# Four PSUM banks, a later residual add and weight splitting inside the pass: a change to one pass of a graph network on one Trainium2 core

## The chip, the cores and the metric

One core of a Trainium2 chip (trn2) runs the whole program in one launch. The metric is the device time of one execution in microseconds (us). A profile is one more execution, recorded by the hardware profiler. PE is TensorE, DVE VectorE, ACT ScalarE, POOL GpSimd, SP SyncE; each works through its own instruction stream in order and waits for the others by semaphores. "PEld" is the weight load of TensorE.

## The reference

Four graph layers, each followed by a residual add and a layer norm, on 10,000 nodes of 512 features with 5,000 edges. Only the second layer and the beginning of the third matter here:

```python
def rgcn_gate_layer(x, row, col, edge_type, basis, att, gate_w, root, bias):
    w = jnp.einsum('rb,bio->rio', att, basis)
    x_j = x[col]
    for r in range(NUM_RELATIONS):
        gate = jax.nn.sigmoid(x_j @ gate_w[r, :, 0])
        msgs.append(gate[:, None] * x_j @ w[r])
    msg = jnp.where((edge_type == 0)[:, None], msgs[0], msgs[1])
    agg = jax.ops.segment_sum(msg, row, num_segments=x.shape[0])
    return agg + x @ root + bias
...
h = jax.nn.relu(rgcn_gate_layer(x, row, col, edge_type, basis1, ..., root1, bias1))
out = rgcn_gate_layer(h, row, col, edge_type, basis2, ..., root2, bias2)
...
x = _layernorm(x + _L1_gnn_ref(x, ...), axis=-1)
x = _layernorm(x + _L2_gnn_ref(x, ...), axis=-1)
```

The third layer (attention) gives a node that receives no edge only its output bias, so that its row of the third norm is the layer norm of x + b_ff.

## The kernel before

After a preparation the program runs ten **passes** (`PASSES`, each a loop over tiles of 128 rows): E1, N2, E2, N3 (the first layer and the first norm), E3 and E4 (gated messages of the two relational sublayers, 42 tiles of sorted edges each), **N5** (79 tiles of nodes), E5 (attention over the edges), E7 and N7 (last layer). Every engine has its own block that goes through the passes in this order; there is no barrier between passes, only the waits written there.

**What N5 does with a tile.** SP loads 128 rows of X.a1 into `xin` (`load`, issued at L1098). PE turns them by four 128x128 transposes into the PSUM tensor `pT` (`turn`, L1308). ACT writes relu of it, rounded to fp32r, as the high half `xT_hi` (`take_high`, L1492), and DVE the remainder `xT_lo` (`take_low`, L1698). ACT writes the bias into a bank of the PSUM tensor `pM` (`set_bank`, L1504), and PE adds 12 matmuls of 512 columns (`dense`: high x high, high x low, low x high for four blocks, L1320 to L1323). SP loads the residual, 128 rows of X.x1 into `res` (`load_residual`, L1109), DVE adds it to the bank into `y` (`add_sums`, L1843). DVE's `statistics` (L1784), `variance` (L1790) and `add_epsilon` (L1795), POOL's `inverse_std` (L1265), DVE's `shift` (L1801) and ACT's `norm_out` (L1583) make the normed tile in `outs`, which SP stores to X.x2 (`store`, L1118). A second norm for nodes without edges follows: POOL's `plain_sum` (L1272), ACT's `plain_square` (L1624), POOL's `plain_inverse` (L1279, L1282), DVE's `plain_scale` (L1835), SP's `store_plain` (L1124).

**What sets the order.** `pipelined(eng, n, (lag, stage), ...)` writes an engine's loop: in iteration j it runs, in the order listed, each stage for tile j - lag; the first iterations are written out, the rest is a hardware loop of four iterations. POOL's are all written out. In N5 before:

```python
pipelined(sp, n, (0, load), (3, load_residual), (8, store), (11, store_plain))
unrolled(n, (0, inverse_std), (3, plain_sum), (4, plain_inverse))          # POOL
pipelined(pe, n, (0, turn), (1, dense))
pipelined(act, n, (0, take_high), (0, set_bank), (5, norm_out), (6, plain_square))
pipelined(dve, n, (2, statistics), (0, take_low), (2, variance), (1, add_sums), (2, add_epsilon), (3, shift),
          (8, plain_scale))
```

`xin`, `res`, `outs`, `y`, `plain` and `plain_out` hold four tiles each, `pT`, `xT_hi` and `xT_lo` two. `pM` has six banks; dense products use two of them in turn (`step.c % 2`), so that `set_bank` of a tile waits for `add_sums` of the tile two before (`evacuated`).

**Weights.** Every 512x512 weight comes by a 1 MB load into one of two `staged` buffers (`load_weights`, L1023), and is split into a high half by ACT (`split_weights_high`, L1033) and a low half by DVE (`split_weights_low`, L1040). That is done ahead of the pass whose name it has in `WEIGHTS`. Ahead of N5 stand three: numbers 7, 8 and 9, the query, key and value weights that E5 will use. Number 9 can only be loaded when 7 is split; SP also loads 10 (after 8 is split) and 11 (after 9 is split) at the head of N5, ahead of all of N5's own loads. The weight that N5 itself uses (root2, number 6) is split ahead of E4.

**The borders of N5.** E4 ends with GpSimd's indirect DMAs that add messages to X.x1 (`scatter`, L1248), which is N5's residual. SP waits for E4's last scaled tile (`scaled`) and all of E4's gates (`gated`, since the gate weights lie in `res`) ahead of N5's loads, and for all of E4's scatters (`scattered`) ahead of the first residual, in its iteration 3. ACT waits for E4's last product and for all scatters ahead of its first `take_high`; PE waits for E4's last `evacuated`. E5's gathers (POOL, L1185) wait for N5's stores and for its last `plain_scale`.

Of the kernel before, what the change touches and what calls it, by code (L numbers as in the profile page):

```python
# [741 lines left out]

def pipelined(eng, n, *stages):

    lag = max(l for l, _ in stages)
    head = lag + 4 + (n - lag) % 4
    for j in range(head):
        for l, stage in stages:  # L750
            if j >= l:
                stage(Step(j - l))
    with eng.Fori(0, (n - head) // 4) as i:
        for s in range(4):
            for l, stage in stages:
                stage(Step(head + s - l, i))
    for j in range(n, n + lag):
        for l, stage in stages:
            if j - l < n:
                stage(Step(j - l))  # L760
# [76 lines left out]
def layers_block(nc, P, x, out, par, drams):  # L837
# [4 lines left out]
    with ctx:  # L842
# [162 lines left out]
        def weights_before(p):  # L1005
            return [(n, w) for n, w in enumerate(WEIGHTS) if w[0] == p]


        WEIGHTS_USED = {"E1": 0, "E2": 0, "N3": 3, "E3": 4, "E4": 6, "N5": 7, "E5": 10,
                        "E7": 12, "N7": 13}  # L1010

        def need_weights(pe, count):
            pe.wait_ge(w_low, count)

        def load_weights(sp, p):

            at = NAMES.index(p)
            upto = min(len(WEIGHTS), 2 + sum(NAMES.index(w[0]) <= at for w in WEIGHTS))
            done = 0 if not at else min(len(WEIGHTS), 2 + sum(NAMES.index(w[0]) < at for w in WEIGHTS))
            for n in range(done, upto):  # L1020
                if n >= 2:
                    sp.wait_ge(w_low, n - 1)
                sp.dma_start(staging(n), WEIGHTS[n][2]).then_inc(w_loaded[n % 2], 16)  # L1023

        def split_weights_high(act, p):
            for n, (_, place, _, k, width, after) in weights_before(p):
                act.wait_ge(w_loaded[n % 2], 16 * (n // 2 + 1))
                if after:
                    wait(act, (v_done if after == "value" else k_done).through("E5") if p == "E7" else product.through(after))
                if after == "N3":  # L1030
                    act.wait_ge(root_done, NODE_STEPS)
                src = staging(n)
                nc.scalar.activation(halves(place)[0][:, 0:k, 0:width], src, ACT.Copy).then_inc(w_high, 1)  # L1033

        def split_weights_low(dve, p):
            for n, (_, place, _, k, width, after) in weights_before(p):
                dve.wait_ge(w_high, n + 1)
                src = staging(n)
                hi, lo = halves(place)
                nc.vector.tensor_tensor(lo[:, 0:k, 0:width], src, hi[:, 0:k, 0:width].bitcast(F32), ALU.subtract)\  # L1040
                    .then_inc(w_low, 1)
# [14 lines left out]
        LOADS = {"N2": X.h, "N3": X.g, "N5": X.a1, "N7": X.x3}  # L1056

        STORE_LAG = {p: {"N5": 8, "N7": 9}.get(p, 7) for p in PASSES}
        WIDTH = {p: DH if p in ("E1", "N2", "E2") else DM for p in PASSES}
# [9 lines left out]
        def _(sp):  # L1069
            for p, n in PASSES.items():  # L1070
# [30 lines left out]
                def load_residual(step, p=p):  # L1101

                    s = res_in.slot(p, step)
                    if p == "N5" and step.c == 0 and step.i is None:
                        wait_all(sp, scattered.through("E4"))
                    if step.c >= 4:
                        wait(sp, RES_USED[p].free(p, step, 4))
                    source = {"N3": x, "N5": X.x1, "N7": X.x3}[p]
                    sp.dma_start(res[:, s, :], node_rows(source, step)).then_inc(res_in.sem(p, step), 16)  # L1109
# [32 lines left out]
                elif p in RESIDUAL:  # L1142
                    q = before(p, RESIDUAL)
                    if q:
                        wait(sp, RES_USED[q].through(q))
                    if p == "N5":
                        wait(sp, gated.through("E4"))
                    if p == "N3":
                        pipelined(sp, n, (0, load), (0, load_residual), (7, store), (10, store_root))
                    elif p == "N5":  # L1150
                        pipelined(sp, n, (0, load), (3, load_residual), (8, store), (11, store_plain))
                    else:
                        pipelined(sp, n, (0, load), (RESIDUAL[p], load_residual), (STORE_LAG[p], store))
# [17 lines left out]
        def _(pool):  # L1171
# [19 lines left out]
            for p, n in PASSES.items():  # L1191
# [102 lines left out]
                elif p == "N3":  # L1294
                    unrolled(n, (0, gathers), (4, inverse_norm), (6, inverse_std))
                elif p == "N5":
                    unrolled(n, (0, inverse_std), (3, plain_sum), (4, plain_inverse))
                elif p == "N7":
                    unrolled(n, (0, gathers), (5, inverse_std))
# [3 lines left out]
        def _(pe):  # L1303
# [23 lines left out]
            for p, n in PASSES.items():  # L1327
# [3 lines left out]
                if q:  # L1331
                    wait(pe, PT_USED[q].through(q))
                    wait(pe, evacuated.through(q))
                if p in ("E3", "E4"):
# [29 lines left out]
                def dense(step, p=p):  # L1364
# [10 lines left out]
                    else:  # L1375
                        high_w, low_w = weights_at(PLACE[p], DM)
                    multiply(pM[:, s2, :], xT_hi[:, s2, :], xT_lo[:, s2, :], high_w, low_w,
                             2 if p == "N3" else 4, DM, not preset).then_inc(product.sem, 1)
# [97 lines left out]
        def _(act):  # L1476
# [3 lines left out]
            for p, n in PASSES.items():  # L1480
                split_weights_high(act, p)
                if p in DENSE:
                    wait(act, product.through(before(p, TRANSPOSED)))
# [18 lines left out]
                def set_bank(step, p=p):  # L1502
                    wait(act, evacuated.free(p, step, 2))
                    nc.scalar.activation(pM[:, step.c % 2, :], (bias2 if p == "N5" else b3)[:, :], ACT.Copy).then_inc(bank_set.sem, 1)  # L1504

# [63 lines left out]
                def norm_out(step, p=p):  # L1569
# [9 lines left out]
                    if p == "N3" and step.c >= 4:  # L1579
                        act.wait_ge(x1_turned, step.number(-3))  # L1580
                    if p == "N5" and step.c >= 4:
                        wait(act, plain_made.free(p, step, 4))
# [77 lines left out]
                elif p == "N5":  # L1660
                    wait_all(act, scattered.through("E4"))
                    pipelined(act, n, (0, take_high), (0, set_bank), (5, norm_out), (6, plain_square))
                elif p == "E5":
# [16 lines left out]
        def _(dve):  # L1680
            for p, n in PASSES.items():
# [156 lines left out]
                def add_sums(step, p=p):  # L1838
# [3 lines left out]
                    wait(dve, finished.free(p, step, 4))  # L1842
                    nc.vector.tensor_tensor(y[:, step.c % 4, :], pM[:, step.c % 2, :], res[:, res_in.slot(p, step), :],  # L1843
                                            ALU.add).then_inc(evacuated.sem, 1)
# [121 lines left out]
                elif p == "N5":  # L1966
# [4 lines left out]
                    nc.vector.tensor_scalar(centred_bias, bff[:, :], bias_mean[:, 0:1], None, ALU.subtract).then_inc(plain_bias, 1)  # L1971
                    pipelined(dve, n, (2, statistics), (0, take_low), (2, variance), (1, add_sums), (2, add_epsilon), (3, shift),
                              (8, plain_scale))
                elif p == "E5":
# [80 lines left out]
```

## Time and profile before

| what | value |
|---|---|
| time, median of 3 runs | 2718.24 us (2717.99 to 2719.78) |
| profiled execution | 2730.85 us, its span 2729.1 us |
| mean granted clock of TensorE | 0.899 of full speed |
| busy in the span | PE 2257.7 us (83%), DVE 1836.8 (67%), ACT 1339.4 (49%), POOL 1217.0 (45%) |
| moved by DMA | 505.82 MB, mean 185 GB/s |

The span runs from the first to the last instruction. "Busy" is the union of an engine's instructions, so a matmul that waits in TensorE's own pipeline counts. The slices and windows give the granted clock (1.00 is 2.4 GHz, 0.50 is 1.2 GHz) and "DMA share", the mean busy share of the core's 16 DMA engines. All times in the rows below are us from the start of the span.

### The profile page before, as it was taken

The page shows a single profiled execution, that of the slowest core. Times are in us where ns is not written, and L with a number is a line of the kernel's source. Part 1 is how long each engine was busy: PE and PEld are TensorE (multiplying, and loading weights), DVE is VectorE, ACT ScalarE, POOL GpSimd, SP SyncE. Part 2 cuts the span into 40 slices and gives each one's busy share as a digit, 9 for nine tenths or more (in the row PEclk, how much of TensorE's full clock was granted, in tenths as well). Part 3 has the DMA queues.
Part 4 walks back from the last instruction along what each step waited for, and adds up shares of the span by engine and source line. Part 5 has one row for each costly group of instructions (what it writes and reads, how often), then busy time and mean ns, then how long its engine had stood idle before and what let it go on. Part 6 is the DMA issues. An engine that isn't in the chain of part 4 may idle for free. (4 is left out here: it accounts for less than half of the span.)

```text
span 2729.1 us, 46866 instructions
## 1 busy us (share of the span) xinstructions
PE 2257.7 (83%) x11365; PEld 1763.3 (65%) x11365; DVE 1836.8 (67%) x4379; ACT 1339.4 (49%) x2521; POOL 1217.0 (45%) x1411
## 2 busy tenths in 40 slices
PE   3677796601799999896996999599999996999997
PEld 2355464300478888685785777478888884777886
DVE  8338130577577777685884777567787786667887
ACT  0123233501467777654554777544454453336776
POOL 3001012576555554386773777712222222325665
PEclk7788898555599999898997999799999997999999
DMA  8998997676566666587786989712222221547887
GB/s 240 225 242 232 235 243 216 192 219 199 165 198 202 202 198 197 168 156 140 143 151 192 300 296 299 254 43 78 89 81 81 85 81 51 159 145 248 276 266 228
DMA packets 273874, 505.82 MB, mean 185 GB/s; under 512 B 39521, under 2 KB 102921, under 8 KB 265720
## 3 DMA queue, kind: packets, MB, share of 16 engines
q1 hardware_dynamic: 215832, 377.24, 45.7%
q0 software_dynamic: 53296, 121.90, 19.0%
q10 hardware_dynamic: 4656, 5.64, 0.8%
q8 instruction: 37, 0.61, 0.1%
q14 instruction: 53, 0.43, 0.1%
HBM read 348.42 MB, written 183.14 MB: 195 GB/s over the span
## 5 line engine op out<-in xcount | busy, mean ns | idle before, releaser
L1320 PE MATMUL pM<-w_hi,xT_hi 128*128 128x512 f32 (+1 forms) x1606 | 670.3, 417 | 20.6 <-DVE xT_lo L1698 12.6
L1323 PE MATMUL pM<-w_hi,xT_lo 128*128 128x512 f32 (+1 forms) x1606 | 636.6, 396 | 0.0
L1322 PE MATMUL pM<-w_lo,xT_hi 128*128 128x512 f32 (+1 forms) x1606 | 633.9, 395 | 0.0
L1320 PEld LDWEIGHTS pM<-w_hi,xT_hi 128*128 128x128 f32 x1606 | 306.2, 191 | 88.3 <-issue 21.3
L1323 PEld LDWEIGHTS pM<-w_hi,xT_lo 128*128 128x128 f32 x1606 | 305.5, 190 | 68.5
L1322 PEld LDWEIGHTS pM<-w_lo,xT_hi 128*128 128x128 f32 x1606 | 307.4, 191 | 52.7
L1265 POOL TENSOR_TENSOR rstd<-ve,half 128x1 f32<-128x1 f32 x277 | 199.0, 719 | 304.9 <-DVE ve L1795 304.6
L1185 POOL DMA_INDIRECT rows<-rows_r,last_D x237 | 257.8, 1088 | 116.6 <-issue 53.5
L1308 PE MATMUL pT<-ident,y 128*128 128x128 f32 x496 | 106.0, 332 | 214.4 <-ACT y L1541 213.1
L1308 PEld LDWEIGHTS pT<-ident,y 128*128 128x128 f32 x496 | 66.8, 164 | 253.5 <-issue 198.4
L1308 PE MATMUL pT<-ident,rows 128*128 128x128 f32 x1112 | 164.1, 277 | 70.1 <-DMA rows<-rows_x,receivers 26.4
L1492 ACT ACTIVATE xT_hi<-pT 128x512 fp32r<-128x512 f32 (+1 forms) x237 | 123.7, 522 | 195.9 <-PE pT L1308 195.8
L1308 PEld LDWEIGHTS pT<-ident,rows 128*128 128x128 f32 x1112 | 137.9, 144 | 97.8 <-issue 71.7
L485 POOL DMA_DIRECT2D rows_h<-low_bc x79 | 42.7, 541 | 346.7 <-ACT low_bc L456 346.7
L1583 ACT ACTIVATE rows<-y,nb,rstd 128x512 f32<-128x512 f32 x237 | 190.4, 804 | 2.1 <-DVE nb L1801 2.1
L1320 PE MATMUL pM<-w_hi,rT_hi 128*128 128x512 f32 x476 | 190.7, 401 | 0.0
L1323 PE MATMUL pM<-w_hi,rT_lo 128*128 128x512 f32 x476 | 186.4, 392 | 0.0
L1728 DVE TENSOR_TENSOR_SCAN scan<-same_run_D,scan,pT 128x128 f32<-128x128 f32 (+1 forms) x312 | 128.6, 464 | 85.2 <-PE pT L1308 82.2
L1322 PE MATMUL pM<-w_lo,rT_hi 128*128 128x512 f32 x476 | 185.9, 391 | 0.0
L1492 ACT ACTIVATE xT_hi<-scan 128x512 fp32r<-128x512 f32 x124 | 78.4, 632 | 200.1 <-PE pM L1323 167.0
L1784 DVE BATCH_NORM_STATS2 stats<-y 128x6 f32<-128x512 f32 x237 | 163.1, 688 | 0.2
L523 PE MATMUL ps_h<-W_sb,xT 128*128 128x256 f32 x632 | 157.7, 394 | 3.1 <-ACT low_bc L456 3.1
(354 smaller groups left out, 4895.4 us busy)
## 6 DMA issues: line engine op xcount, KB each, us to landing
bases<-in_L_gnn_basis_dram SPq DMA_DIRECT2D x64, 960.0 KB, 9.9
rows_x<-rows SPq DMA_DIRECT2D x237, 256.0 KB, 3.2
rows<-rows_x SPq DMA_DIRECT2D x237, 256.0 KB, 4.1
low_bc<-in_x_dram SPq DMA_DIRECT2D x79, 256.0 KB, 9.4
rows<-in_x_dram SPq DMA_DIRECT2D x79, 256.0 KB, 2.8
rows_a<-rows SPq DMA_DIRECT2D x79, 256.0 KB, 2.7
rows<-rows_a SPq DMA_DIRECT2D x79, 256.0 KB, 4.3
out_dram<-rows SPq DMA_DIRECT2D x79, 256.0 KB
```

Of the source, the lines that this page charges most:

```text
L485: pool.dma_start(rows_of(h_rows, c), h_tiles[:, c % 4, :]).then_inc(h_stored[c % 4], 16)
L523: last = nc.tensor.matmul(ps_h[:, 0:DH], xT[:, c % 2, k * 128:(k + 1) * 128], W1_sb[:, k, :], start=k == 0, stop=k == DM // 128 - 1)
L1185: pool.indirect_dma_start(out=tile[:, ring.slot(p, step), 0:width], out_offset=None, in_=source, in_offset=bass.IndirectOffsetOnAxis(ap=ta ...
L1265: nc.gpsimd.tensor_tensor(rstd[:, s:s + 1], ve[:, s:s + 1], half[:, 0:1], ALU.pow).then_inc(rstd_ready.sem, 1)
L1308: last = nc.tensor.transpose(pT[:, s, k * 128:(k + 1) * 128], tile[:, k * 128:(k + 1) * 128], P.ident[:, :])
L1320: nc.tensor.matmul(dst[:, 0:width], hi[:, at], high_w(k), start=begin and k == 0, stop=False, skip_group_check=not begin)
L1322: nc.tensor.matmul(dst[:, 0:width], hi[:, at], low_w(k), start=False, stop=False, skip_group_check=not begin)
L1323: last = nc.tensor.matmul(dst[:, 0:width], lo[:, at], high_w(k), start=False, stop=k == k_tiles - 1, skip_group_check=not begin)
L1492: nc.scalar.activation(xT_hi[:, s2, 0:width], source, ACT.Relu if p == "N5" else ACT.Copy).then_inc(high.sem, 1)
L1583: nc.scalar.activation(outs[:, stored.slot(p, step), :], y[:, s, :], ACT.Identity, scale=rstd[:, s:s + 1], bias=nb[:, s:s + 1]).then_inc(f ...
L1728: last = nc.vector.tensor_tensor_scan(scan[:, s2, k * 128:(k + 1) * 128], side.same_run[:, bass.ds(step.number(0, 128), 128)], pT[:, s2, k ...
L1784: nc.vector.bn_stats(stats[:, s, :], tile).then_inc(bn_done.sem, 1)
```

## The change

It touches only N5 and its two borders:

- `dense`, `set_bank` and `add_sums` use four banks of `pM` in N5. `set_bank` waits for `add_sums` of the tile four before; of the first four tiles, 0 and 1 wait for E4's last copies out of banks 0 and 1, and 2 and 3 for nothing.
- New lags: DVE adds the residual in iteration 3 after the tile's `take_low` (before: 1), and `take_low` is first in the list; all later stages move back with it (`norm_out` 6, `plain_square` 9, `plain_scale` 10, `store` 9, `store_plain` 14; POOL's `plain_sum` 2 and `plain_inverse` 5 behind `inverse_std`).
- Weights 7, 8 and 9 are split inside N5, in quarters of 128x512, one to an iteration: the high quarters on ACT in iterations 4 to 7, 8 to 11 and 20 to 23, the low ones on DVE four iterations later. SP loads 9, 10 and 11 in its iterations 16, 20 and 32. Nothing of this stands ahead of the pass any more.
- Waits: SP's for the gates moves from ahead of the loads to the first residual (iteration 3, behind four loads), where its wait for the scatters already is; ACT's for the scatters at the first `norm_out` (iteration 6). ACT's for E4's last product moves to the first high quarter, PE's for E4's last `evacuated` goes.

```diff
-def pipelined(eng, n, *stages):
+def pipelined(eng, n, *stages, least=0):
...
-    head = lag + 4 + (n - lag) % 4
+    head = max(lag + 4, least)
+    head += (n - head) % 4
...
+        SPLIT_FROM = {"N5": {7: 4, 8: 8, 9: 20}}
...
+        def split_piece_high(act, p, step):
+            for n, at in SPLIT_FROM[p].items():
+                if step.i is None and at <= step.c < at + 4:
+                    k = step.c - at
+                    if k == 0:
+                        act.wait_ge(w_loaded[n % 2], 16 * (n // 2 + 1))
+                        if p == "N5":
+                            wait(act, product.through("E4"))
+                    last = nc.scalar.activation(halves(WEIGHTS[n][1])[0][:, k, :], staging(n)[:, k, :], ACT.Copy)
+                    if k == 3:
+                        last.then_inc(w_high, 1)
+
+        def split_piece_low(dve, p, step):
+            for n, at in SPLIT_FROM[p].items():
+                if step.i is None and at + 4 <= step.c < at + 8:
+                    k = step.c - at - 4
+                    if k == 0:
+                        dve.wait_ge(w_high, n + 1)
+                    hi, lo = halves(WEIGHTS[n][1])
+                    last = nc.vector.tensor_tensor(lo[:, k, :], staging(n)[:, k, :], hi[:, k, :].bitcast(F32), ALU.subtract)
+                    if k == 3:
+                        last.then_inc(w_low, 1)
+
+        def load_next(sp, p, step):
+            for n, at in SPLIT_FROM[p].items():
+                if step.i is None and step.c == at + 12:
+                    sp.wait_ge(w_low, n + 1)
+                    sp.dma_start(staging(n + 2), WEIGHTS[n + 2][2]).then_inc(w_loaded[n % 2], 16)
...
+        BANKS = {p: 4 if p == "N5" else 2 for p in PASSES}
...
                     if p == "N5" and step.c == 0 and step.i is None:
+                        wait(sp, gated.through("E4"))
                         wait_all(sp, scattered.through("E4"))
...
-                        pipelined(sp, n, (0, load), (3, load_residual), (8, store), (11, store_plain))
+                        pipelined(sp, n, (0, load), (3, load_residual), (9, store), (14, store_plain),
+                                  (0, lambda step: load_next(sp, "N5", step)), least=33)
...
-                    unrolled(n, (0, inverse_std), (3, plain_sum), (4, plain_inverse))
+                    unrolled(n, (0, inverse_std), (2, plain_sum), (5, plain_inverse))
...
-                    wait(pe, evacuated.through(q))
+                    if p != "N5":
+                        wait(pe, evacuated.through(q))
...
-                if p in DENSE:
+                if p in DENSE and p != "N5":
                     wait(act, product.through(before(p, TRANSPOSED)))
...
-                    wait(act, evacuated.free(p, step, 2))
-                    nc.scalar.activation(pM[:, step.c % 2, :], (bias2 if p == "N5" else b3)[:, :], ACT.Copy).then_inc(bank_set.sem, 1)
+                    if p != "N5" or (step.i is None and step.c < 2):
+                        wait(act, evacuated.free(p, step, 2))
+                    elif step.c >= 4:
+                        wait(act, evacuated.free(p, step, 4))
+                    nc.scalar.activation(pM[:, step.c % BANKS[p], :], (bias2 if p == "N5" else b3)[:, :], ACT.Copy).then_inc(bank_set.sem, 1)
...
+                    if p == "N5" and step.c == 0 and step.i is None:
+                        wait_all(act, scattered.through("E4"))
                     if p == "N5" and step.c >= 4:
                         wait(act, plain_made.free(p, step, 4))
...
-                    wait_all(act, scattered.through("E4"))
-                    pipelined(act, n, (0, take_high), (0, set_bank), (5, norm_out), (6, plain_square))
+                    pipelined(act, n, (0, take_high), (0, set_bank), (6, norm_out), (9, plain_square),
+                              (0, lambda step: split_piece_high(act, "N5", step)), least=24)
...
-                    pipelined(dve, n, (2, statistics), (0, take_low), (2, variance), (1, add_sums), (2, add_epsilon), (3, shift),
-                              (8, plain_scale))
+                    pipelined(dve, n, (0, take_low), (4, statistics), (4, variance), (3, add_sums), (4, add_epsilon), (5, shift),
+                              (10, plain_scale), (0, lambda step: split_piece_low(dve, "N5", step)), least=28)
```

## Rows read from the trace of the kernel before

**Rows 1.** Windows: length; busy us (instructions) of PE, PEld, DVE, ACT, POOL; clock; DMA share; GB/s.

```profile
1485.00:1510.00 25.00, 25.00 (x127) 20.74 (x126) 18.66 (x53) 19.40 (x40) 20.00 (x30) 1.00 0.81 265
1510.00:1560.00 50.00, 47.65 (x233) 38.20 (x231) 35.40 (x100) 35.43 (x71) 38.65 (x57) 1.00 0.92 299
```

**Rows 2.** Waits in 1450 to 1760: who waited for whom, us in total, times, longest.

```profile
DVE y L1843 <- DMA rows<-rows_x: 65.8, 59, 2.3
...
PE pT L1308 <- DMA rows<-rows_a: 24.2, 1, 24.2
```

**Rows 3.** Timeline 1640 to 1648: start, duration, engine, line, operation [idle before].

```profile
1640.49 0.35 SPq L1124 DMA_DIRECT2D rows_x<-rows  x1
...
1641.55 0.40 SPq L1109 DMA_DIRECT2D rows<-rows_x  x1
...
1646.46 0.69 DVE L1843 TENSOR_TENSOR y<-pM,rows 128x512 f32<-128x512 f32 x1 [1.67 <-DMA rows<-rows_x]
...
1647.86 0.36 SPq L1124 DMA_DIRECT2D rows_x<-rows  x1
```

**Rows 4.** Timeline from the end of E4 to the first transposes of N5.

```profile
1427.45 0.72 ACT L1541 ACTIVATE y<-rows,g 128x512 f32<-128x512 f32 x1
...
1437.60 3.70 ACT L1033 ACTIVATE w_hi<-staged 128x2048 fp32r<-128x2048 f32 x2
...
1441.55 1.70 POOL L1248 DMA_INDIRECT rows_x<-rows,scatter_S  x1 [0.63 <-issue]
...
1450.63 1.91 ACT L1033 ACTIVATE w_hi<-staged 128x2048 fp32r<-128x2048 f32 x1 [9.33 <-DMA staged<-in_L_gnn_W_qkv_dram]
...
1455.51 2.16 SPq L1098 DMA_DIRECT2D rows<-rows_a  x4
...
1461.24 1.94 PE L1308 MATMUL pT<-ident,rows 128*128 128x128 f32 x8 [24.17 <-DMA rows<-rows_a]
```

**Rows 5.** Scatters, us to landing: E4's last one; both passes' min/median/max.

```profile
rows_x<-rows,scatter_S POOLq DMA_INDIRECT x1, 8.1
...
DMA to landing us min/median/max: 4.7/5.1/8.7
```

**Rows 6.** Timeline 1472 to 1500: transposes of N5's tiles 4 and 7.

```profile
1475.65 0.60 PE L1308 MATMUL pT<-ident,rows 128*128 128x128 f32 x4
...
1485.23 0.60 PE L1308 MATMUL pT<-ident,rows 128*128 128x128 f32 x4
```

**Rows 7.** DMA in 1500 to 1740: total; residual loads, KB, median us to landing.

```profile
DMA packets 39058, 71.16 MB, mean 297 GB/s; under 512 B 4333, under 2 KB 4333, under 8 KB 39053
...
rows<-rows_x SPq DMA_DIRECT2D x68, 256.0 KB, 4.2
```

**Rows 8.** The tile staged: duration ns min/median/max of the weight splits.

```profile
L1033 ACT ACTIVATE w_hi<-staged x13: 1056/1900/1909, 470.6 to 2311.8; 128x2048 fp32r<-128x2048 f32 x12, 128x1024 fp32r<-128x1024 f32 x1
L1040 DVE TENSOR_TENSOR w_lo<-staged,w_hi x13: 1226/2292/2293, 471.7 to 2314.1; 128x2048 fp32r<-128x2048 f32 x12, 128x1024 fp32r<-128x1024 f32 x1
```

**Rows 9.** Timeline: first and last of POOL's four instructions for one iteration.

```profile
1643.12 0.79 POOL L1265 TENSOR_TENSOR rstd<-ve,half 128x1 f32<-128x1 f32 x1 [0.24 <-DVE ve L1795]
...
1645.53 0.55 POOL L1282 TENSOR_TENSOR plain_rs<-plain_sq,half 128x1 f32<-128x1 f32 x1
```

**Rows 10.** Timeline at the end of N5: last add, a POOL sum beside a DVE scale, E5's first gather.

```profile
1739.80 0.69 DVE L1843 TENSOR_TENSOR y<-pM,rows 128x512 f32<-128x512 f32 x1 [0.38 <-PE pM L1323]
...
1748.87 1.26 POOL L1272 TENSOR_TENSOR rows<-rows,scan 128x512 f32<-128x512 f32 x1
1748.94 1.48 DVE L1835 TENSOR_SCALAR rows<-rows,plain_rs 128x512 f32<-128x512 f32 x1 [0.71 <-POOL plain_rs L1282]
...
1755.70 3.02 POOL L1185 DMA_INDIRECT rows<-rows_x,gather_D  x1 [1.46 <-DVE rows L1835]
```

**Rows 11.** The line L1835 (plain scale): duration ns min/median/max.

```profile
L1835 DVE TENSOR_SCALAR rows<-rows,plain_rs x79: 473/480/1479, 1492.6 to 1754.3; 128x512 f32<-128x512 f32 x79
```

**Rows 12.** Windows: one of N7, columns as in rows 1.

```profile
2519.00:2539.00 20.00, 20.00 (x101) 16.61 (x100) 17.65 (x44) 15.54 (x26) 12.43 (x14) 1.00 0.92 285
```

More of the change, by code:

```diff
@@ L1013, in need_weights @@
             pe.wait_ge(w_low, count)
+        def split_piece_high(act, p, step):
[24 more added lines that the diff above has]
+                    sp.dma_start(staging(n + 2), WEIGHTS[n + 2][2]).then_inc(w_loaded[n % 2], 16)
         def load_weights(sp, p):
+            if p in SPLIT_FROM:
+                return
             at = NAMES.index(p)
@@ L1025, in split_weights_high @@
         def split_weights_high(act, p):
+            if p in SPLIT_FROM:
+                return
             for n, (_, place, _, k, width, after) in weights_before(p):
@@ L1035, in split_weights_low @@
         def split_weights_low(dve, p):
+            if p in SPLIT_FROM:
+                return
             for n, (_, place, _, k, width, after) in weights_before(p):
@@ L1145, in _ @@
                         wait(sp, RES_USED[q].through(q))
-                    if p == "N5":
-                        wait(sp, gated.through("E4"))
                     if p == "N3":
@@ L1376, in dense @@
                         high_w, low_w = weights_at(PLACE[p], DM)
-                    multiply(pM[:, s2, :], xT_hi[:, s2, :], xT_lo[:, s2, :], high_w, low_w,
+                    multiply(pM[:, step.c % BANKS[p], :], xT_hi[:, s2, :], xT_lo[:, s2, :], high_w, low_w,
                              2 if p == "N3" else 4, DM, not preset).then_inc(product.sem, 1)
@@ L1842, in add_sums @@
                     wait(dve, finished.free(p, step, 4))
-                    nc.vector.tensor_tensor(y[:, step.c % 4, :], pM[:, step.c % 2, :], res[:, res_in.slot(p, step), :],
+                    nc.vector.tensor_tensor(y[:, step.c % 4, :], pM[:, step.c % BANKS[p], :], res[:, res_in.slot(p, step), :],
                                             ALU.add).then_inc(evacuated.sem, 1)
```

## The prediction
> **What bounds the kernel now.** I looked for the pass by the lines of its stages, then read three stretches: its beginning, its steady part and its end. The windows show that PE can run N5 without a pause: from 1485 to 1510 it is busy all 25.0 us. From 1510 on it is busy 47.65 of 50, and the DMA engines are busy 0.92 of the time at 299 GB/s [rows 1]. Undisturbed, a tile takes (1485.23 - 1475.65) / 3 = 3.19 us, which is PE's own work [rows 6]. From the transposes of tile 4 to the end of the last product, where the last add begins, it took 1739.80 - 1475.65 = 264.15 us [rows 6, 10] for 76 products (tiles 3 to 78) and their transposes: 3.48 us each.
>
> The list of waits says what makes the difference. DVE stands 65.8 us, 59 times, in front of the add, for a residual that has not landed [rows 2]. The timeline shows why it is late. SP issues the residual at 1641.55, right behind a plain store at 1640.49 that had waited for DVE's `plain_scale`; it is added at 1646.46, after a wait of 1.67 us; and the plain store of two iterations later goes out at 1647.86 [rows 3]. So a loop of two iterations runs through SP, one DMA and DVE: 1647.86 - 1640.49 = 7.37 us, 3.69 an iteration, where the mean is 3.48. It is bound by a landing of 4.2 us in the median [rows 7], hence by latency first. Everything behind the add on DVE, the next `take_low` first, is late with it, and so is PE.
>
> Ahead of the pass PE stands 24.17 us [rows 4]. The chain there is not the scatters but the weights: two splits on ACT at 1437.60, the load of weight 9 that ACT awaits for 9.33 us, its split at 1450.63, and only then, at 1455.51, four tile loads, with the first transposes at 1461.24 [rows 4].
>
> **The change, part by part.**
>
> *The beginning.* Nothing of the weights stands ahead of SP's loads now. E4's last scaled tile is ready at 1427.45 + 0.72 = 1428.17 [rows 4], so the four loads go out then; even at the 5.73 us from issue to first transposes seen now (1461.24 - 1455.51, [rows 4]) they are there before PE ends E4 (1461.24 - 24.17 = 1437.07). PE turns tiles 0 and 1, waits some 2 us for halves and bank, and makes products 0 to 2 and turn 3 at 3.19 us: until about 1448.5. Tile 4's load stands in SP's queue behind the first residual, which waits for E4's last scatter. That was issued at 1441.55 [rows 4] and took 8.1 us beside a 1 MB weight load that is gone from there; the median is 5.1 [rows 5]: landing 1446.7 to 1449.7. Then 0.8 us to issue (two DMAs of 0.4, [rows 3]) and 4.2 [rows 7] to 5.7 us to land: tile 4 is turned between 1451.7 and 1456.2. I take 1453, nearer the median since the weight load is gone, though the four tile loads now run beside the scatters. Against 1475.65: **-22.7 us** (-19.5 to -24).
>
> *The steady part.* The residual is added three iterations behind `take_low` and still issued about where it was, so it has four iterations, 12.8 us, for a landing of 4.2. The loop of rows 3 no longer closes within two iterations; four banks let PE run as far ahead. What is late next is PE itself or the DMA engines. PE: 76 x 3.19 = 242.4 us. DMA: four transfers of 256 KB (262,144 bytes) a tile. From the release of the residuals (1447.5) to the last product run 75 loads, 79 residuals, about 72 stores and 69 plain stores (by the new lags), 77.3 MB, and three weights, 3.1 MB: 80.5 MB. Now 299 GB/s go at a share of 0.92 [rows 1], 325 at a full one: 248 us, that is until 1695, against 1453 + 242 = 1695 for PE. The two limits coincide, and two streams that are both full don't hide each other's jitter, so I add 5.6 us and take 248 from tile 4's turn, 3.26 a tile: 264.15 - 248 = **-16 us** (-22 if PE alone decides).
>
> The Trainium skill, "DMA: Bandwidth & Descriptors", Specifications, gives about 358 GB/s of HBM for a core. By it, as an estimate, DMA would need 225 us and PE alone would decide, 6 us less than my sum; no window that I read holds such a rate, and the trace's 299 at 0.92 decides.
>
> *The quarters of the weights.* A high quarter costs ACT 1900 / 4 = 475 ns, a low one DVE 2292 / 4 = 573 ns [rows 8]. In 1510 to 1560 there are 233 / 16 = 14.6 tiles, hence per tile 2.42 us of DVE, 2.43 of ACT and 2.65 of POOL [rows 1]. With a quarter they come to 3.0 and 2.9, under 3.19, so PE covers them; without that cover the twelve quarters would cost 6.9 us of DVE. But POOL and DVE can stop each other. A `plain_scale` that started 0.07 us behind POOL's 1.26 us sum took 1.48 us [rows 10] where the median is 0.48 [rows 11]. A low quarter that meets the sum could wait as long: 0 to 12 x 1.28 = 15 us. In the order of the new list it comes right behind `plain_scale`, while POOL is still at `inverse_std` (0.79 us, [rows 9]), so mostly the sum will wait instead: **+1 us**.
>
> The Trainium skill, "SBUF — State Buffer", Who interferes with whom, says that a VectorE instruction with two SBUF inputs contends with a GpSimd instruction that reads SBUF, and that the second to start blocks fully. The low quarters have two such inputs, and they move from a place where POOL was idle to one where it works; this speaks against the change, and the rival below prices it.
>
> *The end.* From the last product to E5's first gather POOL drains 1755.70 - 1739.80 = 15.9 us [rows 10]. With the new lags POOL is behind by two more `inverse_std`, one more sum and three more `plain_inverse`: 2 x 0.55 + 1.28 + 3 x 0.83 = 4.9 us. But POOL now trails by more than its lags ask, so I take **+3 us** (0 to 5).
>
> *At nothing.* The longer written-out heads issue the same instructions. SP's waits for `w_low` ahead of weights 9 to 11 come due when DVE has finished them an iteration earlier. ACT's scatter wait sits at iteration 6, after they have landed. What is queued behind SP's wait at the first residual (load 4 and all later ones) is counted in the beginning.
>
> **Sum:** -22.7 - 16 + 1 + 3 = -34.7 us. The profiled execution (2730.85 us) becomes 2696; it stands 12.6 us above the median, so the median goes from 2718.24 to **2684 us**.
>
> **The rivals.**
>
> 1. *DMA keeps its present mean.* If 297 GB/s [rows 7] is all that this mix gives, 80.5 MB take 271 us, and the last product ends at 1718.5 instead of 1739.8: -21.3 + 1 + 3, about 2701 us. For it: a share already at 0.92. Against it: the loop of rows 3 explains the gaps, and 299 GB/s were moved with some room left. Chance 0.15.
> 2. *DVE and POOL lock each other.* POOL's four instructions take 1646.08 - 1643.12 = 2.96 us of each tile [rows 9], and `plain_scale` now has one iteration for that, not two. If the sum falls on `plain_scale`, each tile costs DVE 1.0 us more [rows 11]: 2.42 + 1.0 = 3.42 us a tile, close to now. Only the beginning is left: -22.7 - 4 + 1 + 3, 2695 us; if all twelve quarters wait for a sum besides, 2709. Against it: from 1485 to 1510 all ran together at 3.19. Chance 0.10.
> 3. *The border does not close.* Should the scatters, now beside four loads, land only as late as the first transposes now (1461), tile 4 is turned at 1466 and -10 is left of the beginning: 2696 us. Chance 0.04.
> 4. *Slower.* More transfers in flight at once lower what the DMA engines give; place: the four streams of N5; the point: 80.5 MB in 1735.8 - 1447.5 = 288 us, so below 279 GB/s. At 270 the last product ends at 1746 and the time is 2728 us. For it: a window of N7 moves 285 at the same 0.92 [rows 12], so the rate at a full share is not fixed. Against it: N5's own mix gives 299. Chance 0.03.
>
> **How the numbers follow.** The forecast has the remaining 0.68, with a range of its own from 2672 (beginning -24, PE alone -22, nothing lost at the end) to 2693. With rivals 1 to 3 the range goes up to 2704. Differences within 0.2% (5.4 us) are about what a measurement of this kernel can't tell from no change. All cases but the last are faster by more than that: faster 0.95, within 0.02, slower 0.03.
>
> **What would show it.** Right: PE's wait ahead of N5's first transposes falls from 24 to about 1 us, with a second one of some 3 to 7 us ahead of tile 4; the wait of the add for `rows_x` is all but gone from the list; transposes come every 3.2 to 3.3 us; DMA share 0.95 or more. Wrong: a spacing of 3.4 or more with the DMA share near 1 (rival 1) or with `plain_scale` near 1.4 us (rival 2); a PE gap beyond 10 us at tile 4 (rival 3); GB/s below 280 (rival 4); or E5's first gather 25 us behind the last product.

## The result and the profile after

The changed kernel takes **2685.47 us** (median of 4 runs, 2684.97 to 2686.54) against 2718.11 for the kernel before (median of 4, with one more run on the chip than shown above): ratio 0.9881, 95% interval 0.9864 to 0.9898. Its profiled execution took 2685.37 us, at the median; that of before was 12.7 us above its own median. Where most of these lie can be seen: the last matmuls of the preparation, long before the change, started 12.4 us earlier in the profile after. The matmul row of the tile `ps_h` (duration min/median/max, first and last start), first before, then after:

```profile
L523 PE MATMUL ps_h<-W_sb,xT x632: 379/379/635, 105.3 to 452.9; 128*128 128x256 f32 x158
```

```profile
L523 PE MATMUL ps_h<-W_sb,xT x632: 378/380/635, 103.2 to 440.5; 128*128 128x256 f32 x158
```

In the profiles of this study these last matmuls started between 440.5 and 452.9 us, whatever was changed in N5. So the two traces, and all runs below, are compared by the parts of N5, each measured from an event of the same trace.

**The beginning**, in the timeline of the changed kernel (start, duration, engine, line, operation; line numbers are those of the changed kernel). It answers to [rows 4]:

```profile
1424.76 0.40 PE L1365 MATMUL pM<-w_hi,xT_lo 128*128 x1
...
1424.99 1.04 PE L1350 MATMUL pT<-ident,rows 128*128 128x128 f32 x8
...
1432.78 1.55 POOL L1290 DMA_INDIRECT rows_x<-rows,scatter_S  x1 [0.65 <-issue]
...
1437.69 0.33 SPq L1152 DMA_DIRECT2D rows<-rows_x  x1
1438.07 0.43 SPq L1140 DMA_DIRECT2D rows<-rows_a  x1
...
1441.21 1.12 PE L1350 MATMUL pT<-ident,rows 128*128 128x128 f32 x4 [4.33 <-DMA rows<-rows_a]
...
1445.95 0.60 PE L1350 MATMUL pT<-ident,rows 128*128 128x128 f32 x4
```

N5's first transposes follow E4's last product (end 1424.76 + 0.40 = 1425.16) at once; the gap of 24 us is gone. E4's last scatter, issued at 1432.78, holds SP until 1437.69; the first residual goes out, tile 4's load behind it, and PE waits 4.33 us for that load. In the 5 us from 1441 the granted clock averages 0.66, so PE ran at 1.2 GHz for most of them, and tile 5 comes 4.74 us behind tile 4, not 3.19.

The four tile loads did hold up E4's scatters. Timeline, and landing of the scatters that POOL issued from 1415 to 1417 and from 1418 to 1419 (median of both passes 5.1, [rows 5]):

```profile
1416.27 1.76 SPq L1140 DMA_DIRECT2D rows<-rows_a  x4
...
1425.05 1.55 POOL L1290 DMA_INDIRECT rows_x<-rows,scatter_S  x1 [5.41 <-ACT rows L1598]
```

```profile
rows_x<-rows,scatter_S POOLq DMA_INDIRECT x1, 8.0
rows_x<-rows,scatter_S POOLq DMA_INDIRECT x1, 7.4
```

After these two slow scatters the next one is late, and the last is issued 1432.78 - 1425.16 = 7.6 us behind E4's last product; before it was 1441.55 - 1437.07 = 4.5 us.

**The steady part**, windows of the changed kernel (length; busy us and instructions of PE, PEld, DVE, ACT, POOL; clock; DMA share; GB/s), to be read beside [rows 1]:

```profile
1441.00:1446.00 5.00, 4.79 (x17) 3.96 (x18) 2.33 (x6) 1.63 (x3) 0.52 (x1) 0.66 1.02 346
1446.00:1500.00 54.00, 54.00 (x272) 44.89 (x271) 46.17 (x119) 42.59 (x84) 39.61 (x56) 1.00 0.87 301
1500.00:1550.00 50.00, 50.00 (x253) 41.51 (x252) 43.69 (x114) 39.37 (x83) 43.68 (x63) 1.00 1.02 368
...
1600.00:1650.00 50.00, 50.00 (x251) 41.50 (x250) 42.04 (x109) 38.56 (x79) 43.96 (x63) 1.00 0.97 328
```

PE is busy without a pause, where it was 47.65 of 50 before. DMA moves 328 GB/s, and 368 in the window in which weight 11 is loaded besides. In the list of waits (1420 to 1770) the add's wait for the residual is down from 65.8 us to one of 5.0, the wait for the first residual:

```profile
DVE y L1891 <- DMA rows<-rows_x: 5.0, 1, 5.0
```

**The end**, timeline: last product, last sum of POOL, E5's first gather and first transposes, to be read beside [rows 10]:

```profile
1684.75 0.39 PE L1365 MATMUL pM<-w_hi,xT_lo 128*128 128x512 f32 x1
...
1700.68 1.26 POOL L1314 TENSOR_TENSOR rows<-rows,scan 128x512 f32<-128x512 f32 x1 [0.67 <-DVE rows L1883]
...
1707.91 2.77 POOL L1227 DMA_INDIRECT rows<-rows_x,gather_D  x1 [1.46 <-DVE rows L1883]
...
1718.03 1.94 PE L1350 MATMUL pT<-ident,rows 128*128 128x128 f32 x8 [32.89 <-DMA rows<-rows_x,receivers]
```

The four parts of N5 in every profile, in us: **beginning** from the end of E4's last product to tile 4's transposes; **steady** from there to the end of the last product; **end** to E5's first gather; **head** to E5's first transposes. The whole times of the runs e1 to e8 are single ones.

| run | time | before, same chip | beginning | steady | end | head | sum |
|---|---|---|---|---|---|---|---|
| before | 2718.11 | | 38.6 | 264.1 | 15.9 | 10.4 | 329.1 |
| changed | 2685.47 | 2718.11 | 16.1 | 243.9 | 22.8 | 10.1 | 292.9 |
| e1_split_ahead | 2702.49 | 2711.36 | 37.5 | 242.4 | 22.8 | 10.2 | 312.8 |
| e2_old_lags | 2703.55 | 2711.36 | 22.2 | 270.3 | 16.2 | 10.3 | 319.0 |
| e3_fifth_stream | 2693.44 | 2711.36 | 15.0 | 259.1 | 22.8 | 9.9 | 306.8 |
| e4_one_column | 2681.34 | 2711.36 | 15.9 | 243.8 | 22.8 | 10.2 | 292.6 |
| e5_add_2 | 2683.36 | 2715.26 | 15.9 | 244.1 | 19.9 | 10.6 | 290.4 |
| e6_inverse_4 | 2679.31 | 2715.26 | 15.6 | 244.1 | 19.6 | 10.1 | 289.3 |
| e7_residual_4 | 2676.18 | 2715.26 | 11.7 | 243.9 | 22.8 | 10.1 | 288.4 |
| e8_head | 2679.91 | 2715.26 | 16.2 | 243.8 | 22.8 | 6.5 | 289.4 |
| e9_all_early | 2670.03 | 2712.97 | 12.3 | 244.3 | 19.6 | 6.9 | 283.1 |
| e10_short | 2674.13 | 2712.97 | 15.7 | 244.0 | 16.9 | 6.8 | 283.4 |
| e11_changed | 2685.27 | 2712.97 | 15.9 | 244.0 | 22.8 | 10.3 | 292.9 |

The changed kernel is 36.2 us shorter in N5: 22.5 at the beginning, 20.2 in the steady part, 0.3 in the head, less 6.8 given back at the end. Everything behind E5's first transposes took 965.6 us after and 963.0 before; with these 2.6 us back, 33.6 remain, and the medians differ by 32.6. Over all profiles that last stretch lies between 961.1 and 965.9 us; what moves it wasn't looked into.

### The profile page after: what moved, and what is told of

It is laid out like the page before. It is cut to its first block and busy times, and to the rows that moved or that the text cites. A ratio compares the mean times of both kernels' runs of the same rounds, so it can differ in the third digit from the quotient of the medians.

```text
span 2683.6 us, 46557 instructions
## 1 busy us (share of the span) xinstructions
PE 2244.3 (84%) x11365; PEld 1760.5 (66%) x11365; DVE 1845.6 (69%) x4388; ACT 1335.2 (50%) x2530; POOL 1222.9 (46%) x1411
```

## The experiments

**Weights ahead of the pass again.** The whole-weight splits and loads return to the head of N5.

```diff
-        SPLIT_FROM = {"N5": {7: 4, 8: 8, 9: 20}}
+        SPLIT_FROM = {}
```

The three stages that call `split_piece_high`, `split_piece_low` and `load_next` go from the lists of N5.

> The changed kernel with the three weights split ahead of the pass again, by the old whole-weight functions and with the old loads at the head of SP's pass; banks, lags and waits stay changed. If the beginning's gain comes from the weights' chain (the prediction's first step), PE stands about 24 us ahead of N5 again, tile 4 is turned some 38 us behind E4's last product (16 us in the changed kernel), tiles still follow at 3.19 us, and the time is about 2685 + 22 = 2707 us. If the scatters, or the moved waits, were what held the beginning, the time stays within 2685 to 2692 us.

Timeline of its beginning (E4's last product ended at 1424.88):

```profile
1425.40 3.70 ACT L1072 ACTIVATE w_hi<-staged 128x2048 fp32r<-128x2048 f32 x2
...
1429.38 1.68 POOL L1289 DMA_INDIRECT rows_x<-rows,scatter_S  x1 [0.85 <-DMA rows_x<-rows,scatter_S]
...
1438.55 1.91 ACT L1072 ACTIVATE w_hi<-staged 128x2048 fp32r<-128x2048 f32 x1 [9.45 <-DMA staged<-in_L_gnn_W_qkv_dram]
...
1443.42 2.01 SPq L1140 DMA_DIRECT2D rows<-rows_a  x4
...
1449.16 1.94 PE L1349 MATMUL pT<-ident,rows 128*128 128x128 f32 x8 [24.29 <-DMA rows<-rows_a]
```

The old chain is back link by link, and with it a beginning of 37.5 us. Its steady part is 242.4 us, 1.5 less than the changed kernel's: PE has no second stop there, and no slow matmuls behind it. So the sum in N5 grows by 20 us, a little under the 22 expected. Here, with no tile loads beside the scatters, E4's last one is issued 4.5 us behind the last product again (1429.38 - 1424.88).

**The old lags, with four banks.**

```diff
-  (0, take_low), (4, statistics), (4, variance), (3, add_sums), (4, add_epsilon), (5, shift), (10, plain_scale)
+  (2, statistics), (0, take_low), (2, variance), (1, add_sums), (2, add_epsilon), (3, shift), (8, plain_scale)
```

ACT's, SP's and POOL's lists are those of before as well, with the weight stages kept.

> The changed kernel with all the old lags (add 1 behind, norm 5, square 6, scale 8, stores 8 and 11, POOL 3 and 4); four banks and the weight quarters stay. If the loop of two iterations through SP, the residual's DMA and DVE set the old pace, tiles come every 3.4 to 3.5 us again, the add waits for rows_x some 50 to 70 us in total, the steady part is 15 to 20 us longer, PE stops a tile or two earlier at the scatters, and E5's first gather comes some 5 us sooner after the last product: 2698 to 2710 us. If the four banks were what counted, tiles come every 3.2 us and the time is 2683 to 2690 us.

Its list of waits (1446 to 1690) and one window, columns as above:

```profile
DVE y L1891 <- DMA rows<-rows_x: 41.4, 38, 4.6
```

```profile
1600.00:1650.00 50.00, 48.47 (x234) 38.77 (x233) 36.23 (x103) 36.20 (x75) 40.02 (x59) 1.00 0.93 303
```

The wait for the residual is back (41.4 us, a little under what was expected), PE has pauses again, and in the window a tile takes 50 / (234 / 16) = 3.42 us. DMA is at a share of 0.93 and 303 GB/s, nearly the pair of [rows 1]. Four banks alone don't bring the pace; the lags, with the order of DVE's list that came with them, do. No run moved the lags without the order, or kept two banks with the new lags.

The steady part is 26 us longer than the changed kernel's, not 15 to 20, and 6 us longer than before. PE is busy 11.41 of 15 us from 1475 and 16.74 of 20 from 1500, just behind the loads of weights 9 and 10 (1473.49 and 1492.06), where the changed kernel has no pause; that weight work inside the pass costs something at the old lags is likely, but no run shows it by itself.

The old lags bring back a second wait as well, which the changed kernel doesn't have: ACT's `plain_square` for POOL's sum (68.4 us here). No run moves one wait without the other, but the trace of before tells them apart. From 1475 to 1510 ACT has 8 such waits, the residual none, and PE doesn't pause. ACT's waits in that stretch (us, times, longest), and its window:

```profile
ACT prod L1624 <- POOL rows L1272: 5.0, 8, 0.9
```

```profile
1475.00:1510.00 35.00, 35.00 (x177) 29.02 (x176) 24.96 (x71) 24.21 (x48) 22.90 (x34) 1.00 0.72 237
```

At the beginning tile 4 comes 6.2 us later, since the add of tile 0 now stands ahead of `take_low` of tile 2 on DVE. The end is back at 16.2 us: its growth comes from the lags, too.

**A fifth stream.** Every normed tile is stored a second time, to rows that nobody reads.

```diff
+                    if p == "N5":
+                        sp.dma_start(edge_rows(X.spare, step), outs[:, stored.slot(p, step), :]).then_inc(again.sem(p, step), 16)
```

`norm_out` also waits until the second store of the tile four before has landed, and ACT waits for all of them ahead of E5.

> The changed kernel, in which N5 stores every normed tile a second time to rows that nobody reads: five transfers of 256 KB a tile, 1.31 MB. If the DMA engines end at 325 GB/s, as the prediction reckoned from the share, a tile takes 4.0 us and the time is about 2685 + 75 x 0.84 = 2748 us. If they can give the 380 to 390 GB/s that the changed kernel's windows show while the weights load, a tile takes 3.4 us: about 2700 us. If more than 411 GB/s, nothing changes: 2685 us.

The DMA view, 1505 to 1680, of the changed kernel and then of this one:

```profile
DMA packets 32245, 58.82 MB, mean 336 GB/s; under 512 B 3544, under 2 KB 3544, under 8 KB 32240
...
q1 hardware_dynamic: 32240, 58.78, 97.6%
```

```profile
DMA packets 38046, 69.39 MB, mean 397 GB/s; under 512 B 4186, under 2 KB 4186, under 8 KB 38041
...
q1 hardware_dynamic: 38041, 69.35, 104.7%
```

At almost the same "busy" share the DMA engines moved 336 and 397 GB/s: the share was all but full long before the engines were. The steady part grew by 15.2 us, or 15.2 / 76 = 0.20 us a tile, to 259.1 / 76 = 3.41 us; five transfers of 262,144 bytes in 3.41 us are 384 GB/s, while single slices reach 408. That is the middle one of the three cases expected. PE, which waited for no tile load from 1505 to 1680 in the changed kernel, waits for them now:

```profile
PEld pT L1353 <- DMA rows<-rows_a: 14.1, 35, 3.0
```

**Quarters of one column.** The twelve quarters on ACT and DVE shrink to one column a block, so most of E5's weights are not split at all.

```diff
-  last = nc.vector.tensor_tensor(lo[:, k, :], staging(n)[:, k, :], hi[:, k, :].bitcast(F32), ALU.subtract)
+  last = nc.vector.tensor_tensor(lo[:, k, 0:1], staging(n)[:, k, 0:1], hi[:, k, 0:1].bitcast(F32), ALU.subtract)
```

The high quarter is cut in the same way.

> The changed kernel with the twelve high and twelve low quarters cut to one column of each block, so that E5 works with weights that are mostly not the query, key and value weights; loads, waits and order stay. If the quarters are hidden behind PE, as the prediction had it with 1 us left, 2683 to 2686 us. If VectorE and GpSimd block each other over them (12 quarters of up to 1.28 us), 2670 to 2680 us.

Its single time, 2681.34 us, lies between the two ranges expected; by parts it is the changed kernel within 0.3 us. The quarters are hidden. In the changed kernel's timeline one sees who paid for them (a sum without a quarter first):

```profile
1504.68 1.29 POOL L1314 TENSOR_TENSOR rows<-rows,scan 128x512 f32<-128x512 f32 x1
```

```profile
1466.00 0.68 DVE L1039 TENSOR_TENSOR w_lo<-staged,w_hi 128x512 fp32r<-128x512 f32 x1
1466.23 1.62 POOL L1314 TENSOR_TENSOR rows<-rows,scan 128x512 f32<-128x512 f32 x1
...
1469.31 0.68 DVE L1039 TENSOR_TENSOR w_lo<-staged,w_hi 128x512 fp32r<-128x512 f32 x1
1469.77 1.38 POOL L1314 TENSOR_TENSOR rows<-rows,scan 128x512 f32<-128x512 f32 x1
```

The low quarter starts first and keeps its 0.68 us; the sum, started during it, is longer by 0.33 and 0.09 us, a little less than the 0.45 and 0.22 us for which the two overlap. All twelve low quarters took 683 to 690 ns.

**How far behind must the add be, and what makes the end longer?** Two runs: the add two iterations behind instead of three, with all later stages of DVE, ACT and SP one iteration earlier (e5, of which DVE's list is shown); and the second norm's `plain_square`, `plain_inverse`, `plain_scale` and `store_plain` one iteration earlier, at 8, 4, 9 and 13 (e6).

```diff
-  (0, take_low), (4, statistics), (4, variance), (3, add_sums), (4, add_epsilon), (5, shift), (10, plain_scale)
+  (0, take_low), (3, statistics), (3, variance), (2, add_sums), (3, add_epsilon), (4, shift), (9, plain_scale)
```

> The changed kernel with the residual added two iterations behind take_low, not three, and all later stages of DVE, ACT and SP's stores one iteration earlier (norm 5, square 8, scale 9, stores 8 and 13). If the loop through SP and the residual only has to have more than two iterations, the steady part stays at 244 us, and the way from the last product to E5's first gather, 22.8 us in the changed kernel, falls by one drain iteration of 2.8 us. If three iterations are needed, the add waits for rows_x again and the steady part grows by 3 us or more.

> The changed kernel with the second norm's square, inverse, scale and store one iteration earlier (8, 4, 9, 13); the residual's add stays. If the longer end comes from the number of POOL iterations behind the last sum, the way from the last product to the first gather falls from 22.8 to 20 to 21.6 us and the steady part stays at 244 us. If POOL, DVE and ACT come too close together, the steady part grows instead.

Both keep the steady part (244.1) and shorten the end, by 2.8 and 3.2 us (e6 to 19.6, just under the 20 to 21.6 expected). So one iteration more than before was enough for the residual, and the third is a loss of 2.8 us at the end.

Why an iteration costs so much there is in the changed kernel's last sums: from 1686.50 on they come every 2.84 us, a round through POOL and DVE. A sum needs the buffer of the tile four before; `plain_scale` frees it, and the `plain_inverse` that this `plain_scale` needs is the last thing that POOL did in the iteration before. The last two sums wait 0.67 us each for it, here and in the row at 1700.68 above; after them three more rounds of `plain_inverse` and `plain_scale` follow, 1.2 us each.

```profile
1697.21 0.49 DVE L1883 TENSOR_SCALAR rows<-rows,plain_rs 128x512 f32<-128x512 f32 x1 [2.12 <-POOL plain_rs L1324]
...
1697.85 1.26 POOL L1314 TENSOR_TENSOR rows<-rows,scan 128x512 f32<-128x512 f32 x1 [0.67 <-DVE rows L1883]
```

The two runs gain in different ways. In e5 the sums still come every 2.84 us, and one falls away. In e6 `plain_inverse` is an iteration further ahead, and the wait is gone: the sums come every 2.66 us and at last 2.19 us behind each other. The last one stands 13.5 us behind the last product (1681.71 + 0.39), not 15.5, and the gather 6.1 us behind it, not 7.2:

```profile
1693.38 1.26 POOL L1314 TENSOR_TENSOR rows<-rows,scan 128x512 f32<-128x512 f32 x1
...
1695.57 1.26 POOL L1314 TENSOR_TENSOR rows<-rows,scan 128x512 f32<-128x512 f32 x1
...
1701.66 2.77 POOL L1227 DMA_INDIRECT rows<-rows_x,gather_D  x1 [1.47 <-DVE rows L1883]
```

**The residual one iteration later.**

```diff
-  (0, load), (3, load_residual), (9, store), (14, store_plain)
+  (0, load), (4, load_residual), (9, store), (14, store_plain)
```

> The changed kernel with SP's residual load, and with it the wait for the gates and scatters, one iteration later (4, not 3), behind the load of tile 4. If PE's second stop, ahead of tile 4, comes from tile 4's load standing in SP's queue behind that wait, tile 4 is turned about 12.5 us behind E4's last product, not 16, and the stop, shorter by 3 us, moves to tile 5. If the residual's landing then comes too late in the steady part, that grows by more than it saves.

Tile 4 is now turned in its turn, at 11.7 us, and the stop moves to tile 5 and shrinks to 0.93 us; the clock stays at 1.00 from 1438 to 1446. The timeline:

```profile
1434.55 0.60 PE L1350 MATMUL pT<-ident,rows 128*128 128x128 f32 x4
...
1438.83 0.66 PE L1350 MATMUL pT<-ident,rows 128*128 128x128 f32 x4 [0.93 <-DMA rows<-rows_a]
```

The steady part stays at 243.9 us, so three iterations are enough for a residual to land.

**The head of E5.** Its 768 KB of biases are loaded right behind N5's last store, and the 1 MB weight of the last pass six iterations into E5.

```diff
-  pipelined(sp, n, (0, load), (3, load_residual), (9, store), (14, store_plain), ...)
+  pipelined(sp, n, (0, load), (3, load_residual), (9, store), (9, load_bqkv), (14, store_plain), ...)
...
-  unrolled(n, (1, spread_share))
+  unrolled(n, (1, spread_share), (6, last_weight))
```

> The changed kernel with two loads moved at the head of E5: the bias of query, key and value is loaded in SP's drain of N5, right behind its last store, and the 1 MB weight of the last pass six iterations into E5. If E5's first gathers are late because they share the DMA engines with these 1.8 MB, E5's first transposes come 7 to 8 us behind the first gather's start, not 10.1. If they wait for GpSimd's own work alone, it stays at 10 us.

The DMA view of E5's first gathers (KB where known, us to landing), changed kernel (1707 to 1722), then this one (1703 to 1720):

```profile
rows<-rows_x,gather_D POOLq DMA_INDIRECT x5, 5.0
rows<-rows_x,receivers POOLq DMA_INDIRECT x4, 5.0
```

```profile
rows<-rows_x,gather_D POOLq DMA_INDIRECT x5, 3.8
rows<-rows_x,receivers POOLq DMA_INDIRECT x4, 3.8
```

PE's first transposes wait for the first gather of `receivers`; its issue in the changed kernel, then its issue and the transposes here:

```profile
1710.99 1.04 POOL L1227 DMA_INDIRECT rows<-rows_x,receivers  x1 [0.31 <-issue]
```

```profile
1709.08 1.04 POOL L1234 DMA_INDIRECT rows<-rows_x,receivers  x1 [0.31 <-issue]
...
1712.51 1.73 PE L1357 MATMUL pT<-ident,rows 128*128 128x128 f32 x7 [29.28 <-DMA rows<-rows_x,receivers]
```

From that issue to the transposes it took 1718.03 - 1710.99 = 7.0 us, and 3.4 here. So the head falls from 10.1 to 6.5 us, a little below the 7 to 8 expected: the gathers had shared the DMA engines with those two loads.

**Together.** e9 joins e6, e7 and e8; e10 joins e5, e8 and a closer second norm (square 7, inverse 4, scale 8). Both ran with the changed kernel on one chip.

> Three edits of the runs before together: residual load and its wait at iteration 4, the second norm's square, inverse, scale and store one iteration earlier, the two loads at the head of E5 moved. If they add up (-4.4 at the beginning, -3.2 at the end, -3.6 in E5's head), E4's last product to E5's first transposes takes about 282 us, not 292.9, and the time stands 11 us below the changed kernel's of the same chip. If the later residual and the closer second norm get in each other's way, the steady part is over 246 us.

> The residual load at iteration 3 as in the changed kernel, but the add two iterations behind and the second norm closer (norm 5, square 7, inverse 4, scale 8, stores 8 and 12), with the two loads of E5's head moved: by the single runs -2.8 - 3.2 - 3.6, about 283 us from E4's last product to E5's first transposes and 9 to 10 us below the changed kernel. If two iterations leave the residual no room once the second norm is closer, the steady part is over 246 us.

> The changed kernel itself, for the comparison on the same chip: about 32 us faster than before (ratio 0.988).

The ratios to the kernel before are 0.9833 (0.9806 to 0.9860) for e9, 0.9853 (0.9826 to 0.9881) for e10 and 0.9883 (0.9859 to 0.9907) for the changed kernel. By parts e9 is 9.8 us and e10 9.5 us shorter than the changed kernel; by the medians it is 15.2 and 11.1, in which the preparation's spread of several us is contained (the four runs of one kernel lay some 10 us apart on this chip). The parts add up to within 1.4 us of what the single runs gave. So e9 beats both kernels; between e9 and e10 the parts don't decide.

## Why the prediction was right

2684 us was forecast, 2685.47 measured, and most of it for the reasons given. That it came so close is in part luck: the steady part gained 4.2 us more than forecast and the end lost 3.8 us more, and inside the beginning, too, two errors made up for each other.

- *The beginning*: -22.7 forecast, -22.5 measured. The weights' chain was the cause, as e1 shows. But the last scatter was taken as issued where it was before, 4.5 us behind E4's last product, and it came at 7.6, since the tile loads held up the two ahead of it. This was made up by what followed: the scatter held SP for 1437.69 - 1432.78 = 4.9 us, just under the 5.1 to 8.1 taken, and tile 4 was turned 1441.21 - 1438.07 = 3.1 us after the issue of its load, not 4.2 to 5.7.
- *The loop through SP, the residual and DVE* set the old pace: e2 brings the wait and the pace back, and e5, with the add two iterations behind, has the full pace. That it was this loop and not ACT's wait for POOL, which no rival named, is read from the trace of before (1475 to 1510) and not from a run of its own. Rival 1, DMA at its present mean, falls with e3.
- *The steady part*: -16 forecast, -20.2 measured. The step that failed is "325 at a full one": a rate divided by the share of busy time was taken for the most that DMA can give, and 5.6 us were added for two full streams. DMA gave 397 GB/s in e3, so PE alone decided: 76 x 3.19 = 242.4 us, which e1 has to the tenth, and 1.5 us for matmuls at 1.2 GHz behind the second stop, which no step of the sum had. The Trainium skill's 358 GB/s ("DMA: Bandwidth & Descriptors", Specifications), set aside there, would have given the better term, though e3 went above it.
- *The quarters*: +1 forecast, 0 measured (e4). A quarter took DVE 0.69 us, not 2292 / 4 = 0.57. The rule of the Trainium skill ("SBUF — State Buffer", Who interferes with whom) agrees with the trace: of two that meet, the second pays (0.09 and 0.33 us above). Here that was POOL's sum, as the order of the list had suggested, and POOL had the time. Rival 2 falls: `plain_scale` took 478 to 489 ns through the whole changed pass.
- *The end*: +3 forecast, with 0 to 5 as bounds; 6.8 measured. The step that failed is "POOL now trails by more than its lags ask". The count of POOL's instructions (4.9 us) was closer. What it lacks is POOL's wait for `plain_scale` ahead of each of its last sums, of which e6 gets about 2 us back (the last sum at 13.5 us, not 15.5).
- *The border* (rival 3): the four loads beside the scatters did delay the last of these, by 3.1 us; it stayed far from the 13 us of the rival, and e7 takes tile 4 out of that queue. *Slower* (rival 4): the rate rose with more in flight, it didn't fall.

## What to carry to other kernels

A wait for a transfer that is issued on time may belong to a loop: follow it from the waiting instruction through the queue that issues the transfer back to the same engine, and count the iterations; one iteration of lag too few costs every tile, one too many only the drain at the end, here 2.8 us; there, look for a buffer that comes free only one round later. Work for the next stage that stands ahead of a pass is hidden for nothing in small pieces inside it, as long as no engine comes to the pace of the pass and the engine that a piece holds up has time to spare. Before calling DMA the bound, add a transfer and see what happens.

## What the runs showed of the hardware

- The DMA engines' busy share says little about room: 0.92 at 299 GB/s before, 0.98 at 336 in the changed kernel, and 1.05 at 397 with a fifth stream. The Trainium skill, "DMA: Bandwidth & Descriptors", Specifications, names about 358 GB/s as the HBM limit of one core; 397 GB/s of loads and stores together were moved here, so the measurement decides.
- A stop of 4.33 us on PE had the granted clock at 0.66 over the next 5 us and cost 1.5 us more; a stop of 0.93 us one tile later (e7) left it at 1.00.
- Two indirect scatters issued beside four loads of 256 KB took 8.0 and 7.4 us to land, where the median of both passes is 5.1.
- Whole executions of one kernel differ by several us in a preparation that no edit touched (its last matmuls started between 440.5 and 452.9 us), so that a gain of 3 us could only be read by parts.
